# A GNN block's output summed in DRAM by accumulating DMAs, with a new order of work within a batch

## The edit

x is stored to `out[b]` by SyncE; GpSimd then issues a DMA that adds `hid` onto it, and later one that adds the whole of `act_t`. `xhy` is gone but for the last batch, which is still summed in SBUF (`last_y`). `relu` waits until the DMA of the batch before has read `act_t`, and `hidden_f32` until the DMA has read its `hid` buffer. x's slot is reloaded after its store and `hidden`. The calls of TensorE, VectorE, ScalarE and GpSimd within a batch come in another order.

```diff
 # SyncE
+            def copy_x(b):
+                sp.wait_ge(x_in[b % SLOTS], 16 * (b // SLOTS + 1))
+                sp.dma_start(out[b], x_sb[:, b % SLOTS, :]).then_inc(x_out[b % SLOTS], 16)
+            copy_x(0)
+            copy_x(1)
             for c in range(B + 1):
                 if has(c) and has(c + SLOTS):
-                    sp.wait_ge(xh_done, c + 1)
+                    sp.wait_ge(hid_done, 2 * c + 2)
+                    sp.wait_ge(x_out[c % SLOTS], 16 * (c // SLOTS + 1))
                     sp.dma_start(x_sb[:, c % SLOTS, :], x[c + SLOTS]).then_inc(x_in[c % SLOTS], 16)
                 if has(c + 1):
                     move_q(c + 1)
-                if has(c - 2):
-                    sp.wait_ge(y_done, 2 * (c - 2) + 2)
-                    sp.dma_start(out[c - 2], xhy[:, (c - 2) % SLOTS, :]).then_inc(y_out[(c - 2) % SLOTS], 16)
+                if has(c + 2) and c + 2 < LAST:
+                    copy_x(c + 2)
 # TensorE, loop over c
                 energies(c, 0)
-                energies(c, 1)
                 if has(c - 2):
                     attend(c - 2, T - 1)
+                energies(c, 1)
                 attend(c - 1, 0)
+                attend(c - 1, 1)
+                energies(c, 2)
+                if has(c - 2):
+                    transform(c - 2, 1)
+                energies(c, 3)
                 if has(c + 1):
                     project_q(c + 1, 0)
-                energies(c, 2)
-                attend(c - 1, 1)
-                energies(c, 3)
-                if has(c - 2):
-                    transform(c - 2, 1)
-                project_u(c, 0)
...
 # VectorE, loop over c
+                if has(c + 2):
+                    both_stats(c + 2)
                 invert_rowsum(c - 1, 1)
                 if has(c - 2):
                     low_ut(c - 1, 0)
                 row_max(c, 0)
-                row_max(c, 1)
                 if has(c - 2):
                     low_ut(c - 1, 1)
...
 # ScalarE
             def hidden_f32(b):
                 act.wait_ge(norm_done, b + 1)
+                if b >= 2:
+                    act.wait_ge(hid_out[b % 2], 16 * (b // 2))
                 hidden(b, False).then_inc(hid_done, 1)
             def relu(b, g):
...
                 if b:
-                    act.wait_ge(y_done, 2 * (b - 1) + g + 1)
+                    act.wait_ge(y_out[(b - 1) % SLOTS], 16 * ((b - 1) // SLOTS + 1))
 # ScalarE, loop over c
                 if has(c + 1):
                     hidden_f32(c + 1)
-                    hidden_high(c + 1)
                 if has(c - 2):
                     high_ut(c - 1, 1)
+                if has(c + 1):
+                    hidden_high(c + 1)
...
 # GpSimd
             def add_hidden(b):
                 pool.wait_ge(hid_done, 2 * b + 2)
-                if b >= SLOTS:
-                    pool.wait_ge(y_out[s], 16 * (b // SLOTS))
-                pool.tensor_tensor(xhy[:, s, :], x_sb[:, s, :], hid[:, b % 2, :], ALU.add).then_inc(xh_done, 1)
+                if b == LAST:
+                    pool.tensor_tensor(last_y[:, :], x_sb[:, b % SLOTS, :], hid[:, b % 2, :], ALU.add).then_inc(xh_done, 1)
+                else:
+                    pool.wait_ge(x_out[b % SLOTS], 16 * (b // SLOTS + 1))
+                    pool.dma_start(out[b], hid[:, b % 2, :], accum_op=ALU.add).then_inc(hid_out[b % 2], 16)
-            def finish(b, g):
-                s = b % SLOTS
-                pool.wait_ge(relu_done, 2 * b + g + 1)
-                pool.wait_ge(xh_done, b + 1)
-                pool.tensor_tensor(xhy[:, s, halves(g)], xhy[:, s, halves(g)], act_t[:, g, :],
-                                   ALU.add).then_inc(y_done, 1)
+            def finish(b):
+                pool.wait_ge(relu_done, 2 * b + 2)
+                pool.wait_ge(hid_out[b % 2], 16 * (b // 2 + 1))
+                pool.dma_start(out[b], act_t[:, :, :], accum_op=ALU.add).then_inc(y_out[b % SLOTS], 16)
 # GpSimd, loop over c
                 scale_u(c - 1, 1)
                 if has(c + 1):
                     low_hidden(c + 1)
-                    add_hidden(c + 1)
-                if has(c - 2):
-                    finish(c - 2, 0)
-                high_prob(c, 2)
                 if has(c + 2):
                     layer_norm(c + 2)
+                if has(c + 1):
+                    add_hidden(c + 1)
                 low_prob(c, 1)
-                scale_u(c, 0)
+                if has(c - 2):
+                    finish(c - 2)
+                high_prob(c, 2)
                 low_prob(c, 2)
                 low_prob(c, 3)
+                scale_u(c, 0)
                 low_prob(c, 4)
-                if has(c - 2):
-                    finish(c - 2, 1)
```

More of the change, by code:

```diff
@@ L48, in gnn_block @@
     SPLIT = 5
+    PARTS = 2
     QUARTER = N // 4
@@ L74, in gnn_block @@
         x_sb = sb("x_sb", [P, SLOTS, N])
-        xhy = sb("xhy", [P, SLOTS, N])
+        last_y = sb("last_y", [P, N])
         hid = sb("hid", [P, 2, N])
@@ L159, in gnn_block @@
         x_in = [sem(f"x_in{i}") for i in range(SLOTS)]
+        x_out = [sem(f"x_out{i}") for i in range(SLOTS)]
+        last_out = sem("last_out")
+        hid_out = [sem(f"hid_out{i}") for i in range(2)]
         y_out = [sem(f"y_out{i}") for i in range(SLOTS)]
@@ L307, in _ @@
                 if i == 0:
-                    sp.wait_ge(y_done, 2 * LAST + 1)
+                    sp.wait_ge(y_done, 1)
                 else:
                     sp.wait_ge(last_y_done, i)
-                sp.dma_start(out[LAST][:, piece], xhy[:, LAST % SLOTS, piece]).then_inc(y_out[LAST % SLOTS], 16)
+                sp.dma_start(out[LAST][:, piece], last_y[:, piece]).then_inc(last_out, 16)
             for s in range(SLOTS):
-                stores = B // SLOTS + (len(pieces) - 1 if s == LAST % SLOTS else 0)
-                sp.wait_ge(y_out[s], 16 * stores)
+                sp.wait_ge(y_out[s], 16 * (LAST // SLOTS + (s < LAST % SLOTS)))
+            sp.wait_ge(last_out, 16 * len(pieces))
         @block.tensor
@@ L353, in attend @@
                         if m == 0 and n % HB == 0:
-                            pe.wait_ge(ut_hi_done, 2 * (b - 1) + n // HB + 1)
-                            pe.wait_ge(ut_lo_done, 2 * (b - 1) + n // HB + 1)
+                            pe.wait_ge(ut_hi_done, PARTS * (b - 1) + n // HB + 1)
+                            pe.wait_ge(ut_lo_done, PARTS * (b - 1) + n // HB + 1)
                         if m == 0:
@@ L482, in _ @@
                 energies(c, 0)
-                energies(c, 1)
                 if has(c - 2):
                     attend(c - 2, T - 1)
+                energies(c, 1)
                 attend(c - 1, 0)
+                attend(c - 1, 1)
[3 more added lines that the diff above has]
+                energies(c, 3)
                 if has(c + 1):
                     project_q(c + 1, 0)
-                energies(c, 2)
-                attend(c - 1, 1)
-                energies(c, 3)
-                if has(c - 2):
-                    transform(c - 2, 1)
-                project_u(c, 0)
+                attend(c - 1, 2)
+                attend(c - 1, 3)
                 energies(c, 4)
-                attend(c - 1, 2)
-                energies(c, 5)
-                attend(c - 1, 3)
                 if has(c + 1):
                     project_q(c + 1, 1)
+                energies(c, 5)
+                project_u(c, 0)
                 attend(c - 1, 4)
                 energies(c, 6)
+                attend(c - 1, 5)
+                energies(c, 7)
                 project_u(c, 1)
-                energies(c, 7)
-                attend(c - 1, 5)
+                attend(c - 1, 6)
                 transform(c - 1, 0)
-                attend(c - 1, 6)
             attend(LAST - 1, T - 1)
@@ L603, in low_ut @@
                 blocks = split_half(g)
-                dve.wait_ge(ut_hi_done, 2 * (b - 1) + g + 1)
+                dve.wait_ge(ut_hi_done, PARTS * (b - 1) + g + 1)
                 dve.scalar_tensor_tensor(ut_lo[:, b % 2, blocks, :], ut[:, b % 2, blocks, :], 2.0 ** SHIFT,
@@ L724, in _ @@
                 if has(c + 2):
-                    both_stats(c + 2)
+                    aggregate(c + 2)
                 if has(c - 2):
                     invert_colsum(c - 2, T - 2)
-                if has(c + 2):
-                    aggregate(c + 2)
+                row_max(c, 1)
+                invert_colsum(c - 1, 0)
                 row_max(c, 2)
+                row_max(c, 3)
+                low_prob(c, 0)
                 if has(c + 1):
                     split_q(c + 1, 0)
-                row_max(c, 3)
-                invert_colsum(c - 1, 0)
+                row_max(c, 4)
+                row_max(c, 5)
+                invert_rowsum(c, 0)
                 add_c(c, 0)
[L736 to L739, removed]
+                invert_colsum(c - 1, 2)
+                row_max(c, 6)
                 if has(c + 1):
                     split_q(c + 1, 1)
-                invert_colsum(c - 1, 2)
```

(61 more changed lines are left out.)

## The computation

```python
# x: (128, 128, 1024); adj: (128, 128), used both as wv and as wt; wq: (32, 128)
h = maximum(layernorm(x, axis=-1), 0)                 # "hidden"
q      = einsum('dc,bcn->bnd', wq, h)
energy = q @ q.T                                      # (b, 1024, 1024)
attn   = softmax(energy, axis=-1)
attn   = attn / (1e-9 + attn.sum(axis=1, keepdims=True))
x_v = einsum('dc,bcn->bdn', wv, h) + bv
x_r = einsum('bdn,bnm->bdm', x_v, attn)
t   = einsum('dc,bcn->bdn', wt, h - x_r) + bt
t   = (t - bn_mean) * rsqrt(bn_var + 1e-5) * gamma + beta
y   = x + (h + relu(t))
```

## Where the time went without the edit

| | before |
|---|---|
| median of the timed runs | 386.38 us |
| the profiled execution's own time | 386.12 us |
| its span, slowest core (all cores 383.2 to 384.4) | 384.3 us |
| granted TensorE clock, cores' means | 0.982 to 0.987 |
| TensorE busy | 353.5 us, 92% |
| VectorE busy | 343.1 us, 89% |
| ScalarE busy | 329.2 us, 86% |
| GpSimd busy | 325.9 us, 85% |
| chain that ended last | PE 88%, DVE 4%, issue 4%, POOL 1%, DMA 1%, ACT 1% |
| hardware DMA queue q1 | 18.81 MB, 15.9% of 16 engines' span |

### One profiled run, no edit

The page is one execution under the profiler, slowest core; times in us unless marked ns, Lnnn a source line. Parts: engine busy times, 40 slices in busy tenths (PEclk is TensorE's granted clock), DMA queues, the critical chain, the costliest instruction groups (busy, mean ns, idle before and its releaser), DMA issues.

```text
span 384.3 us, 9299 instructions; the slowest of 8 cores (383.2 to 384.4 us)
## 1 busy us (share of the span) xinstructions
PE 353.5 (92%) x3639; PEld 288.7 (75%) x3639; DVE 343.1 (89%) x692; ACT 329.2 (86%) x578; POOL 325.9 (85%) x255
## 2 busy tenths in 40 slices
PE   7566999989898998989899898989999898999995
PEld 2234888878787787878788787878878787888894
DVE  4987989999999999999999999999999998989811
ACT  3568889989898999989899998989999898979523
POOL 4466898989999998989999898999989899876811
PEclk9966999999999999999999999999999999999999
DMA  6212020040302103030301203030100101010111
GB/s 162 72 55 70 8 64 9 9 116 9 111 12 83 38 27 100 9 109 16 111 9 55 70 9 111 16 111 7 65 9 9 61 9 56 9 65 2 55 56 57
DMA packets 8253, 19.51 MB, mean 51 GB/s; under 512 B 1552, under 2 KB 3984, under 8 KB 8208
## 3 DMA queue, kind: packets, MB, share of 16 engines
q1 hardware_dynamic: 8064, 18.81, 15.9%
q10 hardware_dynamic: 144, 0.09, 0.1%
HBM read 8.54 MB, written 8.39 MB: 44 GB/s over the span
## 4 chain that ended last, share of the span: by engine, by line
PE 88%; DVE 4%; issue 4%; POOL 1%; DMA 1%; ACT 1%; DVEq 0%; POOLq 0%
PE zpsums L363 26%; PE energy L332 14%; PE zpsums L359 10%; PE zpsums L361 9%; PE zpsums L360 9%; PE bank_a L421 4%; PE bank_b L403 2%; PE bank_b L405 2%; PE bank_b L404 2%; PE bank_a L415 2%; PE bank_a L414 2%; PE bank_a L413 2%; DVE energy L554 1%; PE bank_b L383 1%; DMA first_sb<-in_first 1%
## 5 line engine op out<-in xcount | busy, mean ns | idle before, releaser
L554 DVE TENSOR_SCALAR_CACHE_REDUCE energy<-energy,nbeta 128x1024 f32<-128x1024 f32 x126 | 160.8, 1287 | 6.4 <-PE energy L332 5.7
L969 POOL TENSOR_TENSOR prob_pair<-wide,prob_pair 128x1024 bf16<-128x1024 f32 x60 | 141.6, 2378 | 0.0
L359 PE MATMUL zpsums<-ut_hi,prob_pair 128*128 128x129 f16 x595 | 112.9, 221 | 13.2 <-issue 13.0
L361 PE MATMUL zpsums<-ut_hi,prob_pair 128*128 128x129 f16 x595 | 113.0, 220 | 0.0
L360 PE MATMUL zpsums<-ut_lo,prob_pair 128*128 128x129 bf16 x595 | 113.0, 219 | 0.0
L363 PE MATMUL zpsums<-ut,prob 128*128 128x129 f32 x762 | 112.5, 283 | 0.0
L363 PEld LDWEIGHTS zpsums<-ut,prob 128*128 128x128 f32 x762 | 95.4, 192 | 0.0
L781 ACT ACTIVATE wide<-energy,nbias_up 128x1024 f32<-128x1024 f32 x75 | 83.8, 1117 | 8.5 <-DVE nbias_up L559 7.0
L332 PE MATMUL energy<-q_mov,q_sta 128*128 128x512 f16 x252 | 73.7, 385 | 5.8 <-ACT prob L781 4.6
L359 PEld LDWEIGHTS zpsums<-ut_hi,prob_pair 128*128 128x128 f16 x595 | 57.9, 97 | 25.5 <-issue 15.8
L360 PEld LDWEIGHTS zpsums<-ut_lo,prob_pair 128*128 128x128 f16 x595 | 58.5, 98 | 11.1
(11 more groups left out here) (152 smaller groups left out, 613.8 us busy)
## 6 DMA issues: line engine op xcount, KB each, us to landing
x_sb<-in_x SPq DMA_DIRECT2D x15, 512.0 KB, 5.0
out_y<-xhy SPq DMA_DIRECT2D x15, 512.0 KB, 4.0
q_sta<-q_mov SPq DMA_DIRECT2D x60, 32.0 KB, 1.8
x_sb<-in_x SPq DMA_DIRECT2D x2, 256.0 KB, 3.6
out_y<-xhy SPq DMA_DIRECT2D x1, 256.0 KB, 3.0
out_y<-xhy SPq DMA_DIRECT2D x2, 128.0 KB, 2.0
first_sb<-in_first ACTq DMA_DIRECT2D x1, 84.0 KB, 3.7
more_sb<-in_more SPq DMA_DIRECT2D x1, 64.0 KB, 1.8
```

What stands on the lines that cost most here:

```text
L359: pe.matmul(z, hi, ut_hi[:, b % 2, n, :], start=(n == first), stop=False)
L361: mm = pe.matmul(z, lo, ut_hi[:, b % 2, n, :], start=False, stop=(n == last))
L554: lowest = dve.tensor_scalar(e_block(b, k)[:, :], e_block(b, k)[:, :], nbeta[:, :], None, ALU.mult, ALU.min, accum_out=nbias[:, k:k + 1])
L969: pool.tensor_tensor(prob_lo(b, n), wide[:, n, :], prob_hi(b, n), ALU.subtract).then_inc(pool_lo_done, 1)
```

## Expected

All four engines were taken as nearly full, with TensorE's 12.7 us of waits removable: ceiling 386.4 - 12.7 = 373.7 us. Expected gain 14 x 0.6 = 8.4 us, so 378 us, range 370 to 393.

## Measured

The edit saved 3.1% of the run time.

The changed kernel takes 374.57 us (median of 4 runs, 374.2 to 374.77) against 386.43 us before, run beside it (386.29 to 386.6). The ratio is 0.9692, with a 95% interval of 0.9675 to 0.9709: 3.1% faster.

A forecast was written before the change was run, and what follows sets the result against it.

The forecast's parts named there:

- TensorE's wait of 0.99 us in each batch: TensorE's wait ahead of a hi/lo product of the zpsums: just under 1 us, 14 times, 12.7 us; forecast to go.
- scale_u moves up by over 1 us, so the wait goes: On GpSimd, 4.9 us of additions leave each batch, scale_u starts over 1 us earlier, and TensorE's 1 us wait should go.
- the first attend come one energy step and one attend later: On TensorE, a batch's first attend was said to come later in the new order, helping remove the 1 us wait.
- The price of a DMA issue on GpSimd: Each of two accumulating DMA issues per batch on GpSimd was estimated at 1 to 1.5 us, from smaller neighbouring operations.
- Two thirds of the ceiling, since VectorE is as full as TensorE: In the loop, about two thirds of the 12.7 us of TensorE waits was expected: 0.6 us a batch, 8.4 us.
- The tail: At the kernel's end, 1 us might be given back, since relu of the last batch waits for a DMA.
- The named danger: Late accumulating DMAs hold ScalarE's relu up through its single act_t buffer: 1 us a batch more, about 401 us; slower 0.27.

## Afterwards

### Why the prediction was right

The sign and the size held: 378 us was forecast with a range of 370 to 393, and 374.57 us was measured. The mechanism was half right, and some of the terms were off. That the forecast came this near is in part luck: the loop won 16.6 us where 8.4 us was forecast, and the start, which was not in the sum, lost 4.6 us.

- **Main cause, as measured.** TensorE's wait of 0.99 us in each batch disappeared, and so a batch takes 20.91 us instead of 22.06 us, which is TensorE's own work without idle time. This took both halves of the change. With the new order alone the kernel took 395.56 us against 386.97 us, because GpSimd, at 21.1 us of work, also had to wait 1.55 us a batch for ScalarE. With GpSimd relieved alone (its additions cut to one column) it took 382.37 us, with 0.73 us of the wait left. With both, and no accumulating DMA at all, it took 371.99 us against 387.03 us, at 20.90 us a batch. The DMAs are the means by which GpSimd is relieved; the new order turns the relief into time on TensorE.

- **"scale_u moves up by over 1 us, so the wait goes": the step that failed.** GpSimd's `scale_u` was not the last link. Before, it ended at 210.54 us, but VectorE's `low_ut`, which stood behind a second `row_max`, ended at 212.91 us, and TensorE restarted at 213.02 us. `low_ut` was held, too: it took 0.47 us where it can take 0.28 us, and ended 0.15 us behind GpSimd's `low_hidden`. Taking some 4.3 us off GpSimd won only 0.26 us a batch (22.06 to 21.80): `low_ut` then started 0.9 us earlier against TensorE's stop, but ran into `low_hidden`, took 1.11 us and again ended 0.15 us behind it. The new order puts `low_ut` behind one `row_max`; in the changed kernel it is through 0.8 us before `low_hidden` starts, takes 0.28 us and ends 1.2 us before TensorE needs it. Which move of the order was enough was not tried. The prediction also had the first attend come one energy step and one attend later; the diff doesn't do that. Two energy steps and one attend stand ahead of it in the loop body, before and after; only their order changes.

- **The price of a DMA issue on GpSimd.** It was guessed at 1 to 1.5 us and measured 0.89 to 0.92 us. The Trainium skill, page "SBUF — State Buffer", section "Who interferes with whom", says that DMA traffic never contends with a compute engine. The loop of the changed kernel agrees: 20.91 us a batch with 15.73 MB of such DMAs in all, 20.90 us without them.

- **"Two thirds of the ceiling, since VectorE is as full as TensorE": the mis-sized term.** The ceiling was all 12.7 us of these waits. The forecast had 14 x 0.6 = 8.4 us; the loop gave 14 x 1.15 = 16.1 us. More than the 0.99 us went, as the first product behind the wait also took 0.22 us on the chain where the others take 0.06 us. VectorE was no limit: its busy time was partly waiting, and fell from 343.1 to 316.9 us. The 128x3 operation went from 1.13 to 0.15 us, the larger `low_ut` from 1.63 to 0.67 us. With the old order and GpSimd relieved the first still took 1.13 us, with the new order alone 1.02 us, and 0.15 us only with both; the second took 1.94 us with the new order alone and 0.67 us with GpSimd relieved. So the first gain needs both halves of the change, and the second comes from the relief.

- **A term that was missing: the start.** From the first energy products of the loop to the end, the slowest core took 354.0 us before (384.4 - 30.36) and 337.4 us after (372.3 - 34.92), 16.6 us less. But they started 4.6 us later on that core. A 32 KB move took 5.9 us to land among the new DMAs and held TensorE for 7.6 us (7.0 to 8.5 us on four of the eight cores), where TensorE waited 4.0 us before; that is 3.6 of the 4.6 us. TensorE's granted clock was 0.50 (1.2 GHz) from 30 to 40 us there, in the wait and behind it; before the change its mean over this stretch was 0.66. 16.66 less 4.56 is the 12.1 us by which the span fell. With one `hid` DMA issued 9 to 11 us later, the wait was 3.8 us on that core and the kernel took 373.09 us.

- **The tail** did not lose the 1 us that was allowed for it: from the transform of the batch before the last (353.33 us after, 364.64 us before) to the end it is 19.0 us against 19.8 us.

- **The named danger,** relu held up by a late DMA, did not come: the DMAs land in 5.4 to 6.1 us (median), and no wait of ScalarE for them is among the larger ones. A worse danger was not named. With the same DMAs and the old order the kernel took 466.17 us, because VectorE's `low_prob`, which started while GpSimd issued a DMA, took 9.07 us instead of 1.84 us. With that issue moved behind `scale_u`, `low_prob` took 1.87 us in 13 of 15 batches, and the kernel 393.91 us.

### What to carry to other kernels

When four engines are all above 90% busy in the loop, follow the wait of the bounding engine back to the operation that ended some 0.1 us before its restart. Ask what that operation's own engine was doing until then, and whether the operation itself took longer than it does elsewhere. Relief elsewhere only counts once the queue order lets it through: try order and relief apart and together, since here they were worth +2.2%, -1.3% and -3.9%. After moving work to DMAs issued by GpSimd, look at each two-input VectorE operation that starts during or just behind such an issue, and keep large transfers clear of small moves that TensorE waits for.

### What the runs showed of the hardware that was not expected

A VectorE `tensor_tensor` (128x1024, two SBUF inputs, 1.84 us in the kernel before) took 8.0 to 10.4 us when it started during or just behind a GpSimd DMA issue that a run of three to five GpSimd operations followed directly. It ended 1.1 us after the last of the run. The same operation in the same kernel took 1.87 us when it started 0.7 us ahead of the issue, and in the kernel before it got its turn after the one GpSimd operation under way. The Trainium skill, page "SBUF — State Buffer", section "Who interferes with whom", has VectorE operations with two SBUF inputs contend with GpSimd's reads, and its section "SBUF: two separate sides" has whichever starts first hold the shared ports "for the whole instruction". The turns by one operation agree with it (2.02 us for a 1.04 us cast that waited; `low_ut`, 0.28 us by itself, ended 0.15 us behind the `low_hidden` operation under way); a hold through three to five operations goes beyond it.

The held cases have one mark in the trace: GpSimd's operations behind the issue are recorded as starting 0.3 us before the one ahead of them has ended (209.35 us, where the one before ran from 208.34 to 209.67), and otherwise about 0.04 us. In the changed kernel with the issue moved behind the cast, the operation behind the `hid` issue starts after the issue's end (212.38 against 212.33 us), and VectorE wasn't held. But behind its `act_t` issue the mark is there (221.23 us, where the two operations ahead ran from 217.05 to 221.57), and no two-input `tensor_tensor` of VectorE came in that stretch. So the mark goes with an issue that operations follow without a pause, not with the hold itself. Whether this overlap is the cause stays open.
